# A recurrent mixer: C laid out batch by batch, skip term and old state added on TensorE, one rotation

### Which function is being tuned?

```python
def step(carry, inp):
    z, s = carry
    u_t, dt_t, k_t, Bz_t, Bx_t, Cz_t, Cx_t = inp
    dtE = dt_t[:, :, None, None]
    S = 1.0 / (1.0 + dt_t[..., None] * k_t[..., None] + (dt_t * dt_t)[..., None] * A)
    z = S[..., None] * (z - dtE * A[None, :, :, None] * s + dtE * (Bz_t[..., None] * u_t[:, :, None, :]))
    s = s + dtE * z + dtE * (Bx_t[..., None] * u_t[:, :, None, :])
    y = jnp.einsum('bhn,bhnd->bhd', Cz_t, z) + jnp.einsum('bhn,bhnd->bhd', Cx_t, s)
    return ((z, s), y)
...
y = (y + skip * value) * jax.nn.silu(gate)
return jnp.einsum('bti,oi->bto', y, W_out)
```

### What was edited?

C is written by the last addition of `read_out` with all 64 times of a batch next to each other, and L712 and L732 read it so. The skip is held as four diagonal 128x128 matrices; one product with it adds skip times value into `yp`, and one product with the identity adds the old state `hc`. `post` multiplies `yp` by the gate directly, and makes both rows of the rotation in one operation that reads `yp`. `m1` and `m2` become one tile `mo`; `pq` is held once instead of twice, `iqe` is loaded into `pend`, `sel` is held as one sliding row, and the small load of the next chunk is issued after the input factors of the fourth pair.

```diff
             # sync: order of loads in chunk u
                 load_output_factors(n0 + 2)
                 if more:
-                    load_small(u + 1)
                     load_coefs(u + 1, 1)
                 if u > 0:
                     store_x(u - 1)
                 store_factors(n0 + 3)
                 load_input_factors(n0 + 3)
+                if more:
+                    load_small(u + 1)
                 load_output_factors(n0 + 3)
...
             # tensor: causal_products
                                 mm = pe.matmul(kp[L * i:L * i + L, j, b * L:(b + 1) * L],
                                                turns(bc[r, gp, v, i, :])[:, :, b],
-                                               turns(bc[r, gp, 2 + v, i, :])[:, :, b],
+                                               bc[r, gp, 2 + v, i, b * L:(b + 1) * L],
                                                start=(v == 0), stop=(v == 1), skip_group_check=True)
...
             # tensor: mixed_states
                                 pe.matmul(yp[r, b * L:(b + 1) * L], hpad[r, v, i, b, :],
-                                          turns(bc[r, gp, 2 + v, i, :])[:, :, b],
+                                          bc[r, gp, 2 + v, i, b * L:(b + 1) * L],
                                           start=(b == 0 and i == 0 and v == 0), stop=False, skip_group_check=True)
                     if b == 0 and more:
                         summed(un, gn, 1)
+                pe.matmul(yp[:, 0:UT].rearrange("p (b t) -> p t b", b=B), skip[:, gp, :], turns(valt[:, u % 2, gp, :]),
+                          start=False, stop=False, skip_group_check=True)
+                pe.matmul(yp[:, UT:2 * UT], ident[:], hc[:, gp].rearrange("p v i b e -> p (v i b e)"),
+                          start=False, stop=False, skip_group_check=True)
...
             # vector: inputs writes mo where it wrote m1 and m2; read_out
-                    ins = V.tensor_tensor(bc[:, gp, 2:4, i, :], fc[:, :, i], m[:], ALU.add)
+                    ins = V.tensor_tensor(bc[:, gp, 2:4, i, :].rearrange("p v (b t) -> p v t b", b=B),
+                                          split(fc[:, :, i]), split(mo[:, :, i]), ALU.add)
...
             # vector: post
-                ht, hu = m2[:, 0, :], m1[:].rearrange("p r (k x) -> p r k x", k=2)
-                V.scalar_tensor_tensor(turns(m2[:, 1, :]), turns(valt[:, u % 2, gp, :]), skip[:, gp:gp + 1],
-                                       yp[:, 0:UT].rearrange("p (b t) -> p t b", b=B), ALU.mult, ALU.add)
+                hu = mo[:, 0].rearrange("p r x -> p (r x)")
+                V.tensor_tensor(turns(sg[:, gp, :]), yp[:, 0:UT].rearrange("p (b t) -> p t b", b=B),
+                                turns(sg[:, gp, :]), ALU.mult)
+                link(V.tensor_tensor(hu.rearrange("p (r k x e) -> p r k x e", r=2, k=2, e=DH),
+                                     yp[:, UT:2 * UT].rearrange("p (k x e) -> p k x e", k=2, e=DH)
+                                     .unsqueeze(1).broadcast_to([P, 2, 2, 2 * B, DH]),
+                                     spread(em[:, :, :, 2 * B * gp:2 * B * (gp + 1)]), ALU.mult))
                 hcf = hc[:, gp].rearrange("p v i b e -> p (v i b e)")
-                link(V.tensor_tensor(ht, hcf, yp[:, UT:2 * UT], ALU.add))
-                V.tensor_tensor(sg[:, gp, :], m2[:, 1, :], sg[:, gp, :], ALU.mult)
-                for r in range(2):
-                    ins = V.tensor_tensor(hu[:, r].rearrange("p k (x e) -> p k x e", e=DH),
-                                          ht.rearrange("p (k x e) -> p k x e", k=2, e=DH),
-                                          spread(em[:, r, :, 2 * B * gp:2 * B * (gp + 1)]), ALU.mult)
-                link(ins)
+                hu = hu.rearrange("p (r k x) -> p r k x", r=2, k=2)
                 V.tensor_tensor(hcf.rearrange("p (r x) -> p r x", r=2), hu[:, :, 0, :], hu[:, :, 1, :], ALU.add) \
                     .then_inc(post_ready, 1)
```

More of the change, by code:

```diff
@@ L48, in constants @@
     jn = np.arange(P) // N
-    hn = jn[:, None] * G + np.arange(G)[None]
-    c["sel"] = (hn[:, :, None] == np.arange(H)[None, None]).astype(np.float32)
+    c["sel"] = (jn[:, None] * G + G - 1 == np.arange(H + G - 1)[None]).astype(np.float32)
     c["causal"] = (np.arange(L)[None] >= (np.arange(P) % L)[:, None]).astype(np.float32)
@@ L417, in mixer @@
         ident = sb("ident", [P, P])
-        sel = sb("sel", [P, G, H])
+        sel = sb("sel", [P, H + G - 1])
         causal = sb("causal", [P, L])
@@ L423, in mixer @@
         nega = sb("nega", [P, G])
-        skip = sb("skip", [P, 4])
+        skip = sb("skip", [P, GP, P])
         one = sb("one", [P, 1])
@@ L433, in mixer @@
         pinv = sb("pinv", [P, G, UT])
-        iqe = sb("iqe", [P, LANES])
         pend = sb("pend", [P, 2, LANES])
@@ L443, in mixer @@
         nr = sb("nr", [P, UT])
-        pq = sb("pq", [P, 2, UT])
+        pq = sb("pq", [P, UT])
         fb = sb("fb", [P, 2, 2, UT])
         fc = sb("fc", [P, 2, 2, UT])
-        m1 = sb("m1", [P, 2, UT])
-        m2 = sb("m2", [P, 2, UT])
+        mo = sb("mo", [P, 2, 2, UT])
         km = sb("km", [P, J, UT])
@@ L540, in load_small @@
                 for q in range(3):
-                    sp.dma_start(pq[H * q:H * q + H, u % 2, :], par(u, q)).then_inc(pq_in, 16)
+                    sp.dma_start(pq[H * q:H * q + H, :], par(u, q)).then_inc(pq_in, 16)
                 for j in range(J):
-                    sp.dma_start(iqe[N * j:N * j + N, :].rearrange("p (g b) -> p g b", b=B),
+                    sp.dma_start(pend[N * j:N * j + N, 0, :].rearrange("p (g b) -> p g b", b=B),
                                  heads(par(u, 2)[:, UT - B:UT], j)).then_inc(iqe_in, 16)
@@ L687, in summed @@
                         c = 2 * i + v
-                        mm = pe.matmul(ssp[H * c:H * c + H, 0:UT], sel[:, g, :], sq[:, i, v, :],
+                        mm = pe.matmul(ssp[H * c:H * c + H, 0:UT], sel[:, G - 1 - g:G - 1 - g + H], sq[:, i, v, :],
                                        start=(half == 0), stop=(half == 1))
@@ L925, in spread @@
                 return v.unsqueeze(len(v.shape)).broadcast_to([*v.shape, DH])
-            for i in range(2):
-                V.memset(pq[:, i, :], 1.0)
+            V.memset(pq[:], 1.0)
             V.memset(hc[:], 0.0)
@@ L1014, in factors @@
                     dve.wait_ge(pq_in, 48 * (u + 1))
-                V.tensor_tensor(nr[:], nr[:], pq[:, u % 2, :], ALU.mult).then_inc(fac_ready, 1)
+                V.tensor_tensor(nr[:], nr[:], pq[:], ALU.mult).then_inc(fac_ready, 1)
             def ends(u):
@@ L1020, in ends @@
                 link(V.tensor_copy(pend[:, 1, :].rearrange("p (g b) -> p g b", b=B), pinv[:, :, UT - B:UT]))
-                link(V.tensor_tensor(pend[:, 0], pend[:, 1], iqe[:], ALU.mult))
+                link(V.tensor_tensor(pend[:, 0], pend[:, 1], pend[:, 0], ALU.mult))
                 link(V.tensor_tensor(em[:], phi[:, L], pend[:].unsqueeze(2).broadcast_to([P, 2, 2, LANES]), ALU.mult))
@@ L1036, in inputs @@
                     V.tensor_tensor(split(fb[:, :, i]), rows(1, 0, 2 * gp + i), twice(bc[:, gp, 0, i, :]), ALU.mult)
-                other = [mark(V.tensor_tensor(split(m[:]), rows(0, 1, 2 * gp + i), twice(bc[:, gp, 1, i, :]), ALU.mult))
-                         for i, m in enumerate((m1, m2))]
-                for i, m in enumerate((m1, m2)):
+                other = [mark(V.tensor_tensor(split(mo[:, :, i]), rows(0, 1, 2 * gp + i), twice(bc[:, gp, 1, i, :]),
+                                              ALU.mult)) for i in range(2)]
+                for i in range(2):
                     need(other[i])
-                    V.tensor_tensor(bc[:, gp, 0, i, :], fb[:, 1, i, :], m[:, 1, :], ALU.subtract)
-                    ins = V.tensor_tensor(bc[:, gp, 1, i, :], m[:, 0, :], fb[:, 0, i, :], ALU.subtract)
+                    V.tensor_tensor(bc[:, gp, 0, i, :], fb[:, 1, i, :], mo[:, 1, i, :], ALU.subtract)
+                    ins = V.tensor_tensor(bc[:, gp, 1, i, :], mo[:, 0, i, :], fb[:, 0, i, :], ALU.subtract)
                 ins.then_inc(in_ready, 1)
@@ L1062, in read_out @@
                 dve.wait_ge(in_ready, n + 1)
-                other = [mark(V.tensor_tensor(split(m[:]), rows(1, 1, 2 * gp + i), twice(bc[:, gp, 3, i, :]), ALU.mult))
-                         for i, m in enumerate((m1, m2))]
-                for i, m in enumerate((m1, m2)):
+                other = [mark(V.tensor_tensor(split(mo[:, :, i]), rows(1, 1, 2 * gp + i), twice(bc[:, gp, 3, i, :]),
+                                              ALU.mult)) for i in range(2)]
+                for i in range(2):
                     need(other[i])
-                    ins = V.tensor_tensor(bc[:, gp, 2:4, i, :], fc[:, :, i], m[:], ALU.add)
+                    ins = V.tensor_tensor(bc[:, gp, 2:4, i, :].rearrange("p v (b t) -> p v t b", b=B),
+                                          split(fc[:, :, i]), split(mo[:, :, i]), ALU.add)
                 ins.then_inc(out_ready, 1)
```

(3 more changed lines are left out.)

### What does the profiler show before the change?

How to read it: one execution, slowest core, us unless ns; L and a number is a source line. 1 busy time by engine, 2 the same in 40 slices (tenths; PEclk the granted TensorE clock), 3 DMA queues, 4 the chain that set the end, 5 groups by cost and what they waited for, 6 DMA issues and landing times. The chain is left out here.

```text
span 3042.2 us, 82540 instructions
## 1 busy us (share of the span) xinstructions
PE 2793.8 (92%) x33952; PEld 2126.0 (70%) x33952; DVE 2064.4 (68%) x7111; ACT 1054.0 (35%) x2107; POOL 286.7 (9%) x227
## 2 busy tenths in 40 slices
PE   7955999999999999999999999589879999999998
PEld 3434777787787778778777788433335667888887
DVE  8658999999999999999999899555556101111111
ACT  4633433333343333334333333133324221333332
POOL 0000000000000000000000000000000651443334
PEclk9977999999999999999999999789988999999999
DMA  8874354244435424432542442200006333777776
GB/s 280 233 205 112 74 129 108 71 117 116 102 70 139 107 70 110 123 95 70 140 109 65 112 117 81 83 19 1 1 4 252 114 116 94 200 200 197 194 200 182
DMA packets 250252, 366.08 MB, mean 120 GB/s; under 512 B 58795, under 2 KB 173116, under 8 KB 239164
## 3 DMA queue, kind: packets, MB, share of 16 engines
q1 hardware_dynamic: 227452, 335.99, 39.7%
q0 software_dynamic: 22464, 25.31, 3.9%
HBM read 264.99 MB, written 99.84 MB: 120 GB/s over the span
## 5 line engine op out<-in xcount | busy, mean ns | idle before, releaser
L674 PE MATMUL ring<-valt,wbc 128*128 128x256 f32 x4096 | 956.4, 390 | 32.5 <-DMA valt<-valt_scratch 28.8
L674 PEld LDWEIGHTS ring<-valt,wbc 128*128 128x128 f32 x4096 | 784.2, 195 | 171.4 <-issue 60.9
L826 ACT COPY bc<-ring 128x512 f32<-128x512 f32 x256 | 149.9, 585 | 719.0 <-PE ring L674 719.0
L989 DVE TENSOR_TENSOR uu<-phi,coef 128x64 f32<-128x64 f32 x2048 | 364.9, 221 | 2.3 <-issue 0.2
L995 DVE TENSOR_TENSOR phi<-phi,uu 128x64 f32<-128x64 f32 x2048 | 364.8, 221 | 0.0
L2149 DVE TENSOR_SCALAR f_yr<-fp_y,f_meta 128x256 f32<-128x256 f32 x124 | 54.3, 480 | 421.7 <-PE fp_y L1959 421.7
L732 PE MATMUL yp<-bc,hpad 32*32 32x64 f32 x8192 | 260.4, 289 | 4.0 <-DVE hc L1097 4.0
L732 PEld LDWEIGHTS yp<-bc,hpad 32*32 32x32 f32 x8192 | 225.5, 121 | 50.0 <-issue 49.9
L1959 PE MATMUL fp_y<-f_w,f_hT 128*128 128x256 f32 x992 | 230.7, 386 | 7.9
L2033 ACT ACTIVATE f_hT<-fp_h,f_b 128x256 f32<-128x256 f32 x248 | 117.4, 473 | 328.3 <-PE fp_h L1950 328.3
L1950 PE MATMUL fp_h<-f_xrt,f_w 128*128 128x256 f32 x992 | 226.8, 382 | 0.9 <-ACT f_xrt L2022 0.9
(11 more groups left out here) (233 smaller groups left out, 3767.6 us busy)
## 6 DMA issues: line engine op xcount, KB each, us to landing
f_w<-in_W_dram SPq DMA_DIRECT2D x128, 512.0 KB, 4.5
coef<-par_scratch SPq DMA_DIRECT2D x128, 256.0 KB
fb<-fac_scratch SPq DMA_DIRECT2D x256, 128.0 KB, 3.4
fc<-fac_scratch SPq DMA_DIRECT2D x256, 128.0 KB, 3.9
xg_scratch<-f_fill SPq DMA_DIRECT2D x16, 1032.0 KB, 17.5
f_xr<-xg_scratch SPq DMA_DIRECT2D x64, 258.0 KB, 4.8
vtok_scratch<-p_vtok SPq DMA_DIRECT2D x32, 512.0 KB, 7.9
dub<-vtok_scratch SPq DMA_DIRECT2D x16, 1024.0 KB, 7.3
```

The costliest lines, as they stand in the source:

```text
L674: mm = pe.matmul(ring[:, p % 2, v * UT:(v + 1) * UT], wbc[:, k, g, first + v, :], valt[:, u % 2, k, :], start=(k == 0), stop=(k == 3))
L826: nc.scalar.copy(bc[:, gp, first:first + 2, i // 2, :], o).then_inc(bc_ready, 1)
L989: made[k] = mark(V.tensor_tensor(uu[:, k].rearrange("p i (g b) -> p i g b", b=B), phi[:, t, ::-1, k, :].rearrange("p i (g b) -> p i g b", ...
```

### What were the times without the change?

| | before |
|---|---|
| time, median of 3 runs | 3051.43 us (3049.0 to 3051.97) |
| profiled execution: its own time | 3044.03 us |
| profiled execution: span | 3042.2 us |
| PE busy | 2793.8 us (92%) |
| DVE busy | 2064.4 us (68%) |
| ACT busy | 1054.0 us (35%) |
| mean granted TensorE clock | 0.957 of full speed |
| products of C and B, L712 | 8192 instructions, 152.3 us busy, 305 ns each in flight |
| steps of `evolve`, L989 and L995 | 364.9 and 364.8 us busy, 2048 instructions each |

### Did it help?

Change in run time: -0.76%.

The changed kernel took 3024.07 us (median of 11 runs, 3012.35 to 3034.27) beside 3047.36 us for the kernel before (median of 11): a ratio of 0.9924, 95% interval 0.9907 to 0.994. It is 23 us faster, where 59 to 63 us had been forecast, and the stated range was 2945 to 3035.

The account below looks back on a forecast made before the run. Two engines nearly full together (of 200 us PE busy 192, DVE 188) were taken to bound the kernel, so both needed relief. Each about 60 us lighter gave 3051 - 63 = 2988 us, range 2945 to 3035.

Parts of the forecast that it names:

- the lighter end of a pair: VectorE, end step of each of 64 group pairs: skip, state sum and a half rotation go, 1.04 us less, 60 to 67 us.
- Storing C by batches costs DVE nothing: VectorE, writing C batch by batch: no added time, since a same-sized operation already reads strided at 686 ns.
- TensorE loses 35 to 100 us net: TensorE, whole kernel: cheaper reading of contiguous C outweighs the added products, leaving 35 to 100 us less busy time.
- 75 of it at the old state's products: TensorE, L732: 8192 products reading C contiguously run at L752's pace, 22.6 ns instead of 31.9 each, saving 75 us.
- the two added ones: TensorE: two added 128x128 products of 256 columns at 227 ns each, more where they interrupt small tiles, 29 to 40 us.
- both engines about 60 us lighter: Whole kernel: PE and DVE each about 60 us lighter, so the time falls by nearly that, 3051 - 63 = 2988 us.
- the other side: TensorE, L732: striding is not its slowness, PE only gains two products, about 3071 us; slower given 0.10.
- VectorE's waits for factors: VectorE, waits for factors coming through PE, ScalarE and DMA: may keep some of the gain, no size given.

### Why was the prediction wrong?

The main cause: the kernel has two engines that are nearly full, and the change put a cost on each that the forecast did not have. VectorE was to lose 60 to 67 us and lost 13.7 us of busy time (2064.4 to 2050.7), because the addition that writes C batch by batch went from 686 to 1060 ns, 43 us in its rows. In the two profiled executions VectorE's idle time between 300 and 1900 us stayed (87 and 90 us), and the span fell by 12 us, about what VectorE lost. TensorE did lose 54 us of busy time (2793.8 to 2739.4), but between 300 and 1900 us its waits for instructions rose from 17 to 70 us, and a wait for ScalarE's squares, which was not there before, came to 36 us. Either of the two costs, the write or the instruction waits, taken away alone gave a time not clear of the changed kernel's 3024 us: 3015.4 us with C written contiguously, 3016.6 us with fewer instructions on TensorE. With both taken away it was 2999.7 us, and that is clear of it.

1. Forecast: the lighter end of a pair saves VectorE 60 to 67 us. Right by the rows of the operations, which gave 62 us less (30.3 + 26.6 + 27.2 + 48.2 against 26.7 + 43.6); with the layout of C put back as before, VectorE's whole busy time fell by 54 us, a little less.

2. Forecast: "Storing C by batches costs DVE nothing: the same-sized row L1063 already reads strided at 686." This step failed first. That operation, which multiplies C by the transition matrices, jumps 512 bytes from one time step to the next, but reads four batches, 16 bytes, in a row at each; the new write lays single elements of 4 bytes 256 bytes apart. The write cost 1060 ns instead of 686, and reading both operands by single elements 16 bytes apart, with a contiguous write, cost 1094. In the kernel before, with only the layout of C changed, VectorE got 41 us busier and the kernel 40 us slower (3087 us), although TensorE got 96 us lighter. The Trainium skill says in "SBUF — State Buffer", section "Door 1: The DMA port swizzle", that SBUF has 16-byte cachelines, four fp32 elements, and that each access that crosses to a new line pays a penalty. The trace agrees in three places: 16-byte runs with jumps between them at 681 to 686 ns, single elements at 1060 to 1094, and on TensorE the old state's products at 31.9 ns each strided and 17.3 contiguous.

3. Forecast: TensorE loses 35 to 100 us net, 75 of it at the old state's products, against 29 to 40 for the two added ones. The net busy time was in the range, at 54, but both terms were too small. The old state's products went from 260.4 to 144.3 us, 116 less. The two added products are four instructions of 256 columns, not two, since a product in fp32 stands in the trace as two; by their rows they take 1.32 us per pair, 84 us in 64 pairs. With them and with C in its old layout, the whole busy time of TensorE rose by only 39 us, in part because the granted clock was higher there (1.00 against 0.98 of full speed between 300 and 1900 us).

4. Forecast: with both engines about 60 us lighter, the time falls by nearly that. This step failed too. VectorE was not lighter by that much, and TensorE's idle time between 300 and 1900 us did not stay as it was but rose, from 70 to 114 us: the waits for VectorE and ScalarE that it had before fell from 45 to 6 us, while instruction waits (+53 us) and the wait for the squares of the last projection came in. That last wait had been covered by the first quarter of the slow products; now it is 0.6 us per pair. With the products slow again it was gone. In one instruction stop of 5.5 us, in the middle of like products, the DMA engines were 98.7% full of data for 3.5 us, and TensorE went on only after an instruction packet of 16 KB had begun; all 42 instruction waits between 300 and 1900 us ended 2.2 to 3.5 us after the start of such a packet. Replacing 64 instructions per pair by 8 longer ones (the new state's increment is left out) took the instruction waits from 61 to 13 us and the time from 3015 to 3000 us, with the write contiguous in both, although TensorE was 42 us busier. The granted clock rose with it, from 0.98 to 0.99, and no run tells the two apart.

5. Forecast as the other side: the strided reading is not what makes the old state's products slow, and TensorE only gains work. It did not happen: the same 8192 instructions with contiguous C fell from 31.8 to 17.6 ns each over the whole run.

6. Forecast: VectorE's waits for factors may keep some of the gain. Not in the changed kernel: these waits went from 64.9 to 55.0 us between 300 and 1900 us. They grew only where VectorE was lighter still: to 74.8 us with C written contiguously, to 78.0 with fewer instructions on TensorE besides, and to 94.0 with C in its old layout, where TensorE was busy 1567.6 of 1600 us.

Open stays what the rest is worth: the wait for the squares, 36 us, was in every kernel in which TensorE reads C contiguously and in none in which it reads C with a stride, and no run took it away alone. That the instruction packets were late because data moves held the DMA engines is read from the trace (60% busy in the 3 us before the packets that ended a wait, 36% before the others); no run moved those loads.

### What carries over to other kernels?

A layout change has two sides: price the strided access where it goes as well as where it is taken from, and look at the length of the contiguous run, not at whether the pattern has a jump. Where two engines are both nearly full, an edit is worth about the smaller of the two reliefs at most, so sum each engine by itself and put the waits beside the busy time. Making many small products faster can turn their time into waits for instructions; before counting such a gain, look for "issue" waits in the middle of like instructions.

### What did the runs show of the hardware that had not been expected?

- VectorE, 512 fp32 elements with two operands: 686 ns with contiguous data or runs of 16 bytes, 1060 ns when written 256 bytes apart, 1094 ns when both operands are read 16 bytes apart. These are operands and results in SBUF: the gate reads single elements 256 bytes apart from PSUM and took 417 ns for 256 elements, where its contiguous form before took 425.
- TensorE, products of 32x32 with 64 columns in four row groups: 31.8 ns each with the moving operand 16 bytes apart, 17.6 ns contiguous. Products with a strided stationary operand gained little from a contiguous moving one (the products of C and B, 8192 instructions: 152.3 to 143.8 us).
- TensorE can outrun its instructions: at about 12 ns each (62 instructions in 0.75 us) it stopped for up to 5.5 us. All 42 issue waits between 300 and 1900 us, there and at other products, ended 2.2 to 3.5 us after a 16 KB packet on the instruction queue began.
- The product that writes PSUM transposed (the skip's, time outer over a batch-outer tile) is 434 ns in flight, the like one that writes straight (the old state's with the identity) 391 ns.
